# Attention after the token stage: where ScalarE empties the shared transpose bank, and what VectorE does first in a slot

## The chip, the cores and the metric

One Trainium2 chip; the kernel runs on all 8 cores. Two cores share a sequence of 512 tokens and each computes the token and attention stages for the whole sequence; the later block is split over them. The time is the device time of the slowest core in microseconds. In a core, TensorE (PE) multiplies, VectorE (DVE), ScalarE (ACT) and GpSimd (POOL) do the rest, and SyncE (SP) issues DMAs. Each engine works through its own instructions in order and waits at semaphores for the others.

## The reference, cut to what matters

```python
h = _L0_tok_ref(x, Wq, Wk)                        # token stage, four layers
h = h + _L0_attn_ref(_layernorm(h), wq, ...)      # the stage that changes
h = h + _L0_ffn_ref(_layernorm(h), ...)           # block: attention and 8 experts

# _L0_attn_ref, 16 query heads, 2 key heads of 32 columns, 512 tokens
q = apply_rope((x @ wq.T + bq).reshape(b, l, 16, 32))
k = apply_rope((x @ wk.T + bk).reshape(b, l, 2, 32))
v = (x @ wv.T + bv).reshape(b, l, 2, 32)
scores = einsum('bhgqd,bhkd->bhgqk', q, k) * scale      # causal mask
out = einsum('bhgqk,bhkd->bhgqd', softmax(scores), v)
return out @ wo.T
```

## The kernel before

`attention_stage` goes through four tiles j of 128 tokens, and in each through 16 heads: 64 slots s = 16 j + h. A float32 product is made of three with split operands (`product`, lines 70 to 72: high by low, low by high, high by high), so most tiles have an upper half `_h` (a rounding cast) and a lower half `_l` (the difference).

**In each slot** TensorE computes the scores of head s (L607) into one of two S banks. VectorE (L755) scales, masks, writes them to `Pr` and keeps the row's minimum (`least`; the scale is negative). ScalarE (L693) takes the Exp of it, in place, with the row sum. Three slots later (TURN) TensorE transposes the weights (L613) into one of two T banks, and ScalarE (even heads, L687) or VectorE (odd heads, L761) copies them to `PT`. Every fourth slot the products with V of four heads follow (L624, APPLY = 5). Score s waits for minimum s - 2, the turn of head s for Exp s.

**Steps of the next tile** are laid into these slots by `STEPS`: a step "at" n of tile j runs in slot 16 (j - 1) + n, on whichever engines have a part in it. In tile order: norm (centring on VectorE, L720, at -7), turn (TensorE transposes the tokens into X_bank, L583), turned (ScalarE casts the upper half, L665; VectorE the lower half `XT_l`, L723, semaphore `x_lo`), project (TensorE, at -3, -1, 1, 3), leave (VectorE takes bias and scale out of the banks, L732 to L734; GpSimd turns halves, L551), rope (VectorE, L738 and L740), halve (ScalarE, L671 and L672), lower (VectorE, L745 and L746), and five stacks: TensorE transposes keys (stack 0) or four heads' queries (stacks 1 to 4) into X_bank (L598), and ScalarE copies them to `K_s` (L680) or `Q_s` (L678). Stack i before is made at 12, 14, 16, 18 and 20, and copied a slot later.

**X_bank** is one bank that three uses share: the token transposes, the stacks, and the "spread" at the end of a tile, in slot 16 j + 19: GpSimd widens the reciprocals of the row sums (L560), TensorE transposes them into X_bank (L632), and ScalarE copies them to `spread` (L698). Each use waits for the copy of the one before it (`free`). After the spread, in slot 16 j + 21 (SPLIT), VectorE scales the output (L773), ScalarE casts its upper half (L703), GpSimd makes the lower half (L564), and from slot 16 j + 23 on TensorE multiplies with Wo (ft_Y_bank, four slots); VectorE adds it to H (L776) in slot 16 j + 27 and takes its moments.

**Beside this** the weights of the next stage are halved in pieces, three per tile, in slots 7, 10 and 15 of each 16: VectorE casts (L878), GpSimd subtracts (L882, some 2.4 us).

**Order within a slot.** `slots` calls for each s first the steps (`project`) and then `slot(s)`. So on VectorE a step of the slot is ahead of its minimum, and on ScalarE a copy that belongs to slot s is ahead of the weight copy and the Exp of s, but behind the Exp of s - 1. An engine that waits in a step holds up all that follows on it.

Of the kernel before, what the change touches and what calls it, by code (L numbers as in the profile page):

```python
# [403 lines left out]
def attention_stage(nc, H, const, eps, eps_ok, weights, moments, moments_out, first, blk):  # L404
# [20 lines left out]
    STACKS = 1 + HQ // SIDE  # L425


    STEPS = {("norm", 0): -7, ("turn", 0): -6, ("turned", 0): -5, ("leave", 0): 4, ("rope", 0): 7, ("halve", 0): 8, ("lower", 0): 9}
    STEPS |= {("project", t): 2 * t - 3 for t in range(DT)}
    for i, at in enumerate(range(12, 12 + 2 * STACKS, 2)):  # L430
        STEPS |= {("stack", i): at, ("stacked", i): at + 1}
    FIRST = min(STEPS.values())

    EARLY = 7
    BEFORE = ("norm", "turn", "turned", "project")

    BLK = (7, 10, 15)

# [4 lines left out]
    with ExitStack() as ctx:  # L443
# [43 lines left out]
        def turned_to(w):  # L487
            return PT[w // SIDE % 2][:, 0:w // HQ + 1, w % SIDE]

        def turned_from(w):  # L490
            return T_bank[w % 2][:, 0:width(w)].rearrange("p (k n) -> p k n", n=P)
# [10 lines left out]
        def tile_at(s, step):  # L502

            g = group_at(s - step)
            return g // GROUPS if g is not None and g % GROUPS == GROUPS - 1 else None

        def slots(slot, project):

            for s in range(FIRST - HQ, U + APPLY + ADD + 1):
                for j in range(QT):  # L510
                    for (step, i), at in STEPS.items():
                        early = EARLY if j == 1 and step in BEFORE else 0
                        if (j or step not in BEFORE) and s == (j - 1) * HQ + at - early:
                            project(j, step, i)
                if s >= 0:
                    slot(s)
# [53 lines left out]
        def _(pe):  # L570
# [70 lines left out]
                    mm.then_inc(wo_done, 1)  # L641

            def slot(s):
                if s < U:
                    score(s)
                if 0 <= s - TURN < U:
                    turn(s - TURN)
                if (f := group_at(s)) is not None:
                    apply(f)
                if (j := tile_at(s, SPREAD)) is not None:  # L650
                    spread_out(j)
                for g in range(GROUPS):
                    if (j := tile_at(s, OUT + g)) is not None:
                        out(j, g)
# [4 lines left out]
        def _(act):  # L659
# [20 lines left out]
                        act.copy(K_s[:, :, bass.ts(j, P)], X_bank[:, 0:HKV * P].rearrange("p (h n) -> p h n", h=HKV)).then_inc(st_out, 1)  # L680

            def slot(s):
                if 0 <= s - TURN < U and (s - TURN) % 2 == 0:
                    w = s - TURN
                    act.wait_ge(pt_done, w + 1)
                    act.wait_ge(pv_done, max(w // SIDE - 1, 0))
                    act.copy(turned_to(w), turned_from(w)).then_inc(pt_even, 1)  # L687
                if s < U:
                    j, h = divmod(s, HQ)
                    n, one = width(s), slice(s % NP, s % NP + 1)  # L690
                    act.wait_ge(s_masked, s + 1)
                    act.wait_ge(rden_ok, max(j - 1, 0))
                    act.activation(Pr[s % NP][:, 0:n], Pr[s % NP][:, 0:n], ACT.Exp, bias=least[:, one], scale=-1.0, accum_out=den[:, j % 2, h:h + 1])\  # L693
                       .then_inc(p_done, 1)
                if (j := tile_at(s, SPREAD)) is not None:
                    act.wait_ge(r_done, j + 1)
                    act.wait_ge(o_lo, j)
                    act.copy(spread[:], X_bank[:]).then_inc(r_out, 1)  # L698
                if (j := tile_at(s, SPLIT)) is not None:
                    act.wait_ge(o_norm, j + 1)  # L700

                    act.wait_ge(proj_done, min(j + 3, QT))
                    act.copy(O_h[:].rearrange("p g n -> p (g n)"), O_n[:]).then_inc(o_hi, 1)  # L703
# [5 lines left out]
        def _(dve):  # L709
# [4 lines left out]
            def project(j, step, i):  # L714
                heads = lambda x: x.rearrange("p (h c) -> p h c", c=DH)
                if step == "norm":
# [1 line left out]
                    if j >= 2:  # L718
                        dve.wait_ge(st_lo, j)
                    dve.tensor_scalar(XN, H[:, j], mv[:, j, 0:1], None, ALU.subtract).then_inc(centred, 1)  # L720
                if step == "turned":
                    dve.wait_ge(x_hi, j)
                    dve.tensor_tensor(XT_l[:].rearrange("p t n -> p (t n)"), X_bank[:], XT_h[:].rearrange("p t n -> p (t n)").bitcast(F32),  # L723
                                      ALU.subtract).then_inc(x_lo, 1)
# [22 lines left out]
                       .then_inc(st_lo, 1)  # L747


            def slot(s):  # L750
                if s < U:
                    n = width(s)
                    dve.wait_ge(s_done, s + 1)
# [3 lines left out]
                if 0 <= s - TURN < U and (s - TURN) % 2:  # L757
                    w = s - TURN
                    dve.wait_ge(pt_done, w + 1)
                    dve.wait_ge(pv_done, max(w // SIDE - 1, 0))  # L760
                    dve.tensor_copy(turned_to(w), turned_from(w)).then_inc(pt_odd, 1)  # L761
                if (j := tile_at(s, INVERT)) is not None:
                    dve.wait_ge(p_done, (j + 1) * HQ)

                    dve.wait_ge(widened, max(j - 1, 0))
                    dve.reciprocal(rden[:, j % 2], den[:, j % 2]).then_inc(rden_ok, 1)
# [10 lines left out]
                    dve.wait_ge(added, j + 1)  # L777
                    moments_out.take(dve, H, j)

            slots(slot, project)  # L780


class Moments:
# [1008 lines left out]
```

## Time and profile before

| | |
|---|---|
| median of 3 runs | 488.74 us (487.93 to 489.35) |
| the profiled execution | 489.27 us |
| its span on the slowest core (5) | 487.2 us; all cores 482.2 to 487.2 |
| attention stage, 107 to 236 us: PE busy | 92.9 us |
| ... DVE, ACT, POOL busy | 83.8, 72.4, 42.6 us |
| granted TensorE clock, mean of the span | 0.926 |

The slots 0 to 63 run from 118 to 222 us. Busy time of an engine counts its instructions but not what it waits; a wait is given with the instruction that ended it. A line of a timeline is one instruction, or a run of equal ones (x4), with its start and the time from its start to its end; TensorE's instructions overlap.

### The profile page before, as it was taken

To read this page: it belongs to the slowest core of one execution; us is meant where nothing else is said; L and a number is where in the kernel's file an instruction comes from. 1 tells how busy PE (TensorE), PEld (TensorE's weight loads), DVE (VectorE), ACT (ScalarE), POOL (GpSimd) and SP (SyncE) were. 2 spreads that over 40 slices of the span, in tenths; PEclk is the share of its full clock that TensorE was granted. 3 is DMA by queue.
4 is the path that set the end of the run, shared out by engine and by line. 5 is a ranking of instruction groups with operands and counts; after the bars stand their busy time and mean duration, and the time that the engine had idled before them with its cause. 6 is when DMAs were issued, how large, how long until landed. Compare 5 with 4: busy or idle time off the path is not lost. (4 is left out here: it accounts for less than half of the span.)

```text
span 487.2 us, 7380 instructions; the slowest of 8 cores (482.2 to 487.2 us)
## 1 busy us (share of the span) xinstructions
PE 388.0 (80%) x2496; PEld 327.4 (67%) x2496; DVE 294.6 (60%) x688; ACT 238.0 (49%) x547; POOL 165.4 (34%) x108
## 2 busy tenths in 40 slices
PE   0699999757587877785299997768799959989995
PEld 0688988646474655564178785557588749979994
DVE  2455665743748688574565686698977635952333
ACT  2377775324565666755023444777455432553430
POOL 0255663001344333243002231195400000777850
PEclk9999999997578999999669999789999987889999
DMA  8900000009600000000420000590000009774001
GB/s 215 302 23 1 1 1 0 1 5 297 218 1 1 2 1 0 3 1 1 105 89 0 2 2 0 158 326 17 1 1 1 1 8 281 254 230 134 3 0 43
DMA packets 25060, 33.29 MB, mean 68 GB/s; under 512 B 4672, under 2 KB 15168, under 8 KB 24896
## 3 DMA queue, kind: packets, MB, share of 16 engines
q1 hardware_dynamic: 25024, 32.83, 21.7%
q8 instruction: 20, 0.33, 0.3%
q14 instruction: 16, 0.13, 0.1%
HBM read 32.30 MB, written 0.52 MB: 67 GB/s over the span
## 5 line engine op out<-in xcount | busy, mean ns | idle before, releaser
L693 ACT ACTIVATE at_Pr<-at_Pr,at_least 128x128 f32<-128x128 f32 (+3 forms) x64 | 36.0, 563 | 31.5 <-DVE at_least L755 31.0
L755 DVE CUSTOM_DVE_ANT_0 at_Pr<-at_S_bank,all_mask 128x128 f32<-128x128 f32 (+3 forms) x64 | 31.0, 487 | 30.0 <-PE at_S_bank L607 29.4
L1473 POOL TENSOR_TENSOR ew_Wd_l<-ew_Wd_in,ew_Wd_h 128x1024 fp32r<-128x1024 f32 x8 | 19.9, 2483 | 69.5 <-ACT ew_Wd_h L1463 69.5
L882 POOL TENSOR_TENSOR bw_W_l<-bw_W_in,bw_W_h 128x1024 fp32r<-128x1024 f32 x12 | 28.5, 2373 | 42.3 <-DVE bw_W_h L878 42.3
L1468 POOL TENSOR_TENSOR ew_W_l<-ew_W_in,ew_W_h 128x2048 fp32r<-128x2048 f32 x7 | 32.3, 4616 | 15.2 <-ACT ew_W_h L1458 15.2
L165 POOL TENSOR_TENSOR tok_E_l<-all_H,tok_E_h 128x512 fp32r<-128x512 f32 x16 | 21.3, 1333 | 45.3 <-ACT tok_E_h L325 24.6
L1342 ACT ACTIVATE ba_Pr<-ba_Pr,ba_least 128x256 f32<-128x256 f32 (+1 forms) x32 | 19.8, 618 | 26.2 <-DVE ba_least L1378 26.1
L613 PE MATMUL at_T_bank<-all_ident,at_Pr 128*128 128x128 f32 x160 | 29.5, 285 | 1.1 <-DVE at_PT L761 0.6
L1384 DVE TENSOR_SCALAR ba_Pr<-ba_Pr,ba_rden 128x256 f32<-128x256 f32 (+1 forms) x32 | 29.0, 908 | 0.0
L70 PE MATMUL bp_bank<-bw_W_h,bp_XT_l 128*128 128x512 f32 x64 | 26.8, 419 | 0.6 <-DVE bp_XT_l L1143 0.6
L1300 PE MATMUL ba_T_bank<-all_ident,ba_Pr 128*128 128x128 f32 x96 | 17.0, 287 | 12.8 <-DVE ba_PT_l L1388 12.4
L72 PE MATMUL bp_bank<-bw_W_h,bp_XT_h 128*128 128x512 f32 x64 | 26.0, 406 | 0.0
L607 PE MATMUL at_S_bank<-at_K_s,at_Q_s 128*128 128x128 f32 (+3 forms) x64 | 25.2, 404 | 0.9 <-DVE at_least L755 0.8
L71 PE MATMUL bp_bank<-bw_W_l,bp_XT_h 128*128 128x512 f32 x64 | 25.9, 405 | 0.0
L1300 PEld LDWEIGHTS ba_T_bank<-all_ident,ba_Pr 128*128 128x128 f32 x96 | 11.1, 144 | 19.7 <-DVE ba_Pr L1384 15.2
L992 POOL TENSOR_TENSOR bp_rs<-bp_q_raw,bp_sin 128x128 f32<-128x128 f32 x16 | 8.5, 559 | 45.4 <-DVE bp_q_raw L1171 43.3
L1282 POOL TENSOR_TENSOR bw_W_l<-bw_W_in,bw_W_h 128x1024 fp32r<-128x1024 f32 x8 | 19.0, 2410 | 13.5 <-ACT bw_W_h L1356 13.5
L70 PE MATMUL ft_Q_bank<-tok_W_h,tok_ET_l 128*128 128x256 f32 x64 | 20.7, 323 | 3.6 <-issue 2.6
L613 PEld LDWEIGHTS at_T_bank<-all_ident,at_Pr 128*128 128x128 f32 x160 | 20.4, 143 | 4.4 <-issue 1.5
L70 PE MATMUL ex_G_bank<-ex_X_h,ew_W_l 128*128 128x256 f32 x64 | 20.6, 322 | 3.2 <-POOL ew_W_l L1468 1.8
L598 PE MATMUL at_X_bank<-all_ident,at_stack 128*128 128x128 f32 x72 | 12.3, 291 | 13.1 <-ACT at_Q_s L678 4.9
L1595 ACT CAST ex_A_h<-ex_hidden 128x512 fp32r<-128x512 f32 x8 | 5.0, 619 | 36.3 <-PE ex_Y_bank L72 25.9
(269 smaller groups left out, 1364.4 us busy)
## 6 DMA issues: line engine op xcount, KB each, us to landing
bw_W_in<-in_blk_w SPq DMA_DIRECT2D x6, 1024.0 KB, 15.1
bw_W_in<-in_blk_wo SPq DMA_DIRECT2D x8, 512.0 KB, 9.7
ew_W_in<-in_wg SPq DMA_DIRECT2D x8, 512.0 KB, 6.8
ew_W_in<-in_wu SPq DMA_DIRECT2D x8, 512.0 KB, 8.3
ew_Wd_in<-in_wd SPq DMA_DIRECT2D x8, 512.0 KB, 8.9
tok_W_in<-in_tok_w SPq DMA_DIRECT2D x1, 1536.0 KB, 14.1
aw_W_in<-in_attn_w SPq DMA_DIRECT2D x1, 1280.0 KB, 16.9
bp_norm<-in_blk_norm SPq DMA_DIRECT2D x1, 1280.0 KB, 7.6
```

What stands on the lines that cost most here:

```text
L70: pe.matmul(out, a_l, b_h, start=start, stop=False)
L71: pe.matmul(out, a_h, b_l, start=False, stop=False)
L72: return pe.matmul(out, a_h, b_h, start=False, stop=stop)
L165: pool.tensor_tensor(E_l[level % 2][:, j], H[:, j], E_h[level % 2][:, j].bitcast(F32), ALU.subtract).then_inc(enc_lo, 1)
L607: pe.matmul(S_bank[w % 2][:, 0:n], Q_s[:, w % RING], K_s[:, h // G, 0:n], start=True, stop=True).then_inc(s_done, 1)
L613: mm = pe.transpose(T_bank[w % 2][:, bass.ts(k, P)], Pr[w % NP][:, bass.ts(k, P)], ident[:])
L693: act.activation(Pr[s % NP][:, 0:n], Pr[s % NP][:, 0:n], ACT.Exp, bias=least[:, one], scale=-1.0, accum_out=den[:, j % 2, h:h + 1])\
L755: dve.tensor_tensor_reduce(out=Pr[s % NP][:, 0:n], in0=S_bank[s % 2][:, 0:n], in1=mask[:, SEQ - n:SEQ], scale=-SCALE, scalar=-MASKED, op0= ...
L882: pool.tensor_tensor(self.piece(self.W_l, i), self.piece(self.W_in, i), self.piece(self.W_h, i).bitcast(F32), ALU.subtract).then_inc(self. ...
L1300: mm = pe.transpose(T_bank[w % 2][:, bass.ts(k, P)], Pr[w % NP][:, bass.ts(k, P)], ident[:])
L1384: dve.tensor_scalar(Pr[w % NP][:, 0:n], Pr[w % NP][:, 0:n], rden[:, one], None, ALU.mult).then_inc(p_norm, 1)
L1468: engine.tensor_tensor(lo[:], raw[:], hi[:].bitcast(F32), ALU.subtract).then_inc(self.lo, 1)
```

## The change

ScalarE casts the token tile ("turned") in the slot in which TensorE transposes it, a slot earlier, and VectorE's lower half becomes a step of its own ("left") in the slot where it was. Each stack is copied out of X_bank in the slot in which it is made, ahead of that slot's weight copy and Exp, in place of a slot later. The stacks are made at 12, 14, 16, 20 and 23, so that the spread (slot 16 j + 19, which is 19 for the next tile) lies between stacks 2 and 3. The spread's transposes and its copy move to the head of their slot. On VectorE a new function `lead` runs ahead of the steps: it holds the minimum and, for odd heads, the copy of the turned weights, which were in `slot` behind the steps. No instruction is added or taken away.

```diff
--- before.py
+++ after.py
@@ -425,14 +425,14 @@
     STACKS = 1 + HQ // SIDE
 
 
-    STEPS = {("norm", 0): -7, ("turn", 0): -6, ("turned", 0): -5, ("leave", 0): 4, ("rope", 0): 7, ("halve", 0): 8, ("lower", 0): 9}
+    STEPS = {("norm", 0): -7, ("turn", 0): -6, ("turned", 0): -6, ("left", 0): -5, ("leave", 0): 4, ("rope", 0): 7, ("halve", 0): 8, ("lower", 0): 9}
     STEPS |= {("project", t): 2 * t - 3 for t in range(DT)}
-    for i, at in enumerate(range(12, 12 + 2 * STACKS, 2)):
-        STEPS |= {("stack", i): at, ("stacked", i): at + 1}
+    for i, at in enumerate((12, 14, 16, 20, 23)):
+        STEPS |= {("stack", i): at, ("stacked", i): at}
     FIRST = min(STEPS.values())
 
     EARLY = 7
-    BEFORE = ("norm", "turn", "turned", "project")
+    BEFORE = ("norm", "turn", "turned", "left", "project")
 
     BLK = (7, 10, 15)
 
@@ -504,9 +504,11 @@
             g = group_at(s - step)
             return g // GROUPS if g is not None and g % GROUPS == GROUPS - 1 else None
 
-        def slots(slot, project):
+        def slots(slot, project, lead=None):
 
             for s in range(FIRST - HQ, U + APPLY + ADD + 1):
+                if lead and s >= 0:
+                    lead(s)
                 for j in range(QT):
                     for (step, i), at in STEPS.items():
                         early = EARLY if j == 1 and step in BEFORE else 0
@@ -641,14 +643,14 @@
                     mm.then_inc(wo_done, 1)
 
             def slot(s):
+                if (j := tile_at(s, SPREAD)) is not None:
+                    spread_out(j)
                 if s < U:
                     score(s)
                 if 0 <= s - TURN < U:
                     turn(s - TURN)
                 if (f := group_at(s)) is not None:
                     apply(f)
-                if (j := tile_at(s, SPREAD)) is not None:
-                    spread_out(j)
                 for g in range(GROUPS):
                     if (j := tile_at(s, OUT + g)) is not None:
                         out(j, g)
@@ -680,6 +682,10 @@
                         act.copy(K_s[:, :, bass.ts(j, P)], X_bank[:, 0:HKV * P].rearrange("p (h n) -> p h n", h=HKV)).then_inc(st_out, 1)
 
             def slot(s):
+                if (j := tile_at(s, SPREAD)) is not None:
+                    act.wait_ge(r_done, j + 1)
+                    act.wait_ge(o_lo, j)
+                    act.copy(spread[:], X_bank[:]).then_inc(r_out, 1)
                 if 0 <= s - TURN < U and (s - TURN) % 2 == 0:
                     w = s - TURN
                     act.wait_ge(pt_done, w + 1)
@@ -692,10 +698,6 @@
                     act.wait_ge(rden_ok, max(j - 1, 0))
                     act.activation(Pr[s % NP][:, 0:n], Pr[s % NP][:, 0:n], ACT.Exp, bias=least[:, one], scale=-1.0, accum_out=den[:, j % 2, h:h + 1])\
                        .then_inc(p_done, 1)
-                if (j := tile_at(s, SPREAD)) is not None:
-                    act.wait_ge(r_done, j + 1)
-                    act.wait_ge(o_lo, j)
-                    act.copy(spread[:], X_bank[:]).then_inc(r_out, 1)
                 if (j := tile_at(s, SPLIT)) is not None:
                     act.wait_ge(o_norm, j + 1)
 
@@ -718,7 +720,7 @@
                     if j >= 2:
                         dve.wait_ge(st_lo, j)
                     dve.tensor_scalar(XN, H[:, j], mv[:, j, 0:1], None, ALU.subtract).then_inc(centred, 1)
-                if step == "turned":
+                if step == "left":
                     dve.wait_ge(x_hi, j)
                     dve.tensor_tensor(XT_l[:].rearrange("p t n -> p (t n)"), X_bank[:], XT_h[:].rearrange("p t n -> p (t n)").bitcast(F32),
                                       ALU.subtract).then_inc(x_lo, 1)
@@ -747,7 +749,7 @@
                        .then_inc(st_lo, 1)
 
 
-            def slot(s):
+            def lead(s):
                 if s < U:
                     n = width(s)
                     dve.wait_ge(s_done, s + 1)
@@ -759,6 +761,8 @@
                     dve.wait_ge(pt_done, w + 1)
                     dve.wait_ge(pv_done, max(w // SIDE - 1, 0))
                     dve.tensor_copy(turned_to(w), turned_from(w)).then_inc(pt_odd, 1)
+
+            def slot(s):
                 if (j := tile_at(s, INVERT)) is not None:
                     dve.wait_ge(p_done, (j + 1) * HQ)
 
@@ -777,7 +781,7 @@
                     dve.wait_ge(added, j + 1)
                     moments_out.take(dve, H, j)
 
-            slots(slot, project)
+            slots(slot, project, lead)
 
 
 class Moments:
```

## Rows read from the trace of the kernel before

**Rows 1.** The waits from 105 to 235 us: waiting line, releaser, us, times, longest.

```profile
ACT at_Pr L693 <- DVE at_least L755: 31.0, 29, 2.9
...
PE ft_Y_bank L70 <- POOL at_XT_l L564: 9.3, 4, 2.9
PE at_X_bank L583 <- DVE at_raw L720: 8.5, 3, 4.1
...
PE at_X_bank L598 <- ACT at_Q_s L678: 4.9, 5, 1.5
...
PE at_X_bank L598 <- DVE at_XT_l L723: 2.8, 2, 1.6
PE at_X_bank L598 <- ACT at_spread L698: 2.7, 3, 1.0
...
PE at_X_bank L598 <- ACT at_K_s L680: 2.4, 2, 2.1
```

**Rows 2.** Timeline, slots 44 to 46: start, us, engine, line, tiles, idle before.

```profile
187.46 0.38 PE L598 MATMUL at_X_bank<-all_ident,at_stack 128*128 128x128 f32 x2
...
190.31 0.56 DVE L755 CUSTOM_DVE_ANT_0 at_Pr<-at_S_bank,all_mask 128x384 f32<-128x384 f32 x1
...
191.52 0.35 ACT L680 CAST at_K_s<-at_X_bank 128x256 fp32r<-128x256 f32 x1
...
192.02 0.63 PE L598 MATMUL at_X_bank<-all_ident,at_stack 128*128 128x128 f32 x4 [2.11 <-ACT at_K_s L680]
...
192.40 0.43 PE L607 MATMUL at_S_bank<-at_K_s,at_Q_s 128*128 128x384 f32 x1
```

**Rows 3.** Timeline, the table load and the first halving on ScalarE.

```profile
118.05 1.28 ACT L693 ACT_TABLE_LOAD   x1
...
127.40 1.03 ACT L671 CAST at_stack<-at_raw 128x1024 fp32r<-128x1024 f32 x1
```

**Rows 4.** Groups by form on ScalarE, 107 to 235 us.

```profile
L693 ACT ACTIVATION_READ_ACCUMULATOR at_Pr<-at_Pr,at_least 128x1 f32 x64 | 12.1, 189 | 0.0
L693 ACT ACTIVATE at_Pr<-at_Pr,at_least 128x512 f32<-128x512 f32 x16 | 11.6, 723 | 6.7 <-DVE at_least L755 6.7
...
L678 ACT CAST at_Q_s<-at_X_bank 128x512 fp32r<-128x512 f32 x16 | 9.1, 566 | 1.1 <-PE at_X_bank L598 1.1
...
L693 ACT ACTIVATE at_Pr<-at_Pr,at_least 128x128 f32<-128x128 f32 x16 | 6.4, 402 | 8.0 <-DVE at_least L755 7.9
L687 ACT COPY at_PT<-at_T_bank 128x512 f32<-128x512 f32 x8 | 4.6, 579 | 2.7 <-PE at_T_bank L613 2.6
```

**Rows 5.** Timeline, L745 alone (slot -7), and slots 24 to 26.

```profile
114.02 1.23 DVE L745 TENSOR_TENSOR at_stack<-at_raw,at_stack 128x1024 fp32r<-128x1024 f32 x1 [1.31 <-ACT at_stack L672]
...
154.41 2.37 POOL L882 TENSOR_TENSOR bw_W_l<-bw_W_in,bw_W_h 128x1024 fp32r<-128x1024 f32 x1 [1.64 <-DVE bw_W_h L878]
...
155.53 2.33 DVE L745 TENSOR_TENSOR at_stack<-at_raw,at_stack 128x1024 fp32r<-128x1024 f32 x1
...
156.84 0.28 PE L607 MATMUL at_S_bank<-at_K_s,at_Q_s 128*128 128x256 f32 x1
...
158.64 0.66 PE L583 MATMUL at_X_bank<-all_ident,at_raw 128*128 128x128 f32 x4 [0.59 <-DVE at_raw L720]
```

**Rows 6.** Timeline of TensorE, slots 48 to 52.

```profile
195.17 0.48 PE L607 MATMUL at_S_bank<-at_K_s,at_Q_s 128*128 128x512 f32 x1
...
200.91 0.63 PE L632 MATMUL at_X_bank<-all_ident,at_rs 128*128 128x128 f32 x4 [1.20 <-ACT at_Q_s L678]
...
202.59 0.63 PE L598 MATMUL at_X_bank<-all_ident,at_stack 128*128 128x128 f32 x4 [1.05 <-ACT at_spread L698]
...
202.97 0.48 PE L607 MATMUL at_S_bank<-at_K_s,at_Q_s 128*128 128x512 f32 x1
```

**Rows 7.** Timeline, the spread of the last tile (slot 67).

```profile
225.44 0.66 PE L632 MATMUL at_X_bank<-all_ident,at_rs 128*128 128x128 f32 x4 [1.45 <-POOL at_rs L560]
```

**Rows 8.** Windows: busy us by engine (count), granted TensorE clock, DMA share, GB/s.

```profile
122.00:127.00 5.00, 3.97 (x22) 3.02 (x22) 3.71 (x16) 3.10 (x14) 1.55 (x2) 0.50 1.01 339
```

## The prediction

> **What bounds the kernel now.** I read the waits of the attention stage first (118 to 222 us for its 64 slots), then its timeline slot by slot, then the ScalarE groups by form. The waits [rows 1] show that no engine is the bound: they wait for each other. ScalarE's Exp stood 31.0 us behind VectorE's minimum. That is not by itself time of the kernel, since TensorE is three slots ahead of the weights it transposes. What counts is where TensorE, which all share, stood: 9.3 us in the output product behind GpSimd's lower half, 8.5 us in the token transposes (L583) behind the centring on VectorE, and 12.8 us in front of the stack transposes (L598): 4.9 for the query copies, 2.4 for the key copy, 2.7 for the copy of the spread, 2.8 for the token tile's lower half. The first three of those four, 10.0 us, are the edit's aim: each is a copy out of X_bank that ScalarE does one slot late, behind an Exp, which is behind a minimum, which is behind whatever VectorE does first.
>
> The clearest case is tile 2's end [rows 2]: TensorE finished the key stack (slot 44) at about 187.85. The copy ran at 191.52, since the Exp of slot 44 waited for its minimum at 190.31. TensorE stood 2.11 us and went on at 192.02.
>
> **The parts, and what each is worth.** Times are from one execution; I follow six stretches and ask at each end how much earlier TensorE is.
>
> *Slots 0 to 10.* Query waits of 1.5 and 1.2 us (in the 4.9 of [rows 1]) go. But VectorE's order changes too: "leave" of tile 1 (slot 4) now stands behind the minimum of its own slot, that behind score 4, and that behind the first turn of weights, which needs Exp 0. Exp 0 gets later: the table load [rows 3] ran at 118.05 while ScalarE had nothing to do; now the copy of slot 0 stands ahead of the Exp, and the load begins when it is over, about 119.4 in place of 118.05. From there to the halving (L671) ScalarE has 1.28 of load, 8 Exps of 0.40 + 0.19, two query copies of 0.57 [rows 4] and three copies of about 0.27, 8.0 us in all: it gets to L671 at 127.4, where it began before [rows 3]. Behind L671 the chain lower, norm, token transposes is the old one, and TensorE waits for it (4.1 of the 8.5). So the removed waits move into that wait. I take -0.2 us; ends: -1.3 (the whole load) and +1.0 (the chain starts by the removed waits earlier, less the load).
> The Trainium skill (ScalarE: Activation LUTs, "What ACT_TABLE_LOAD costs") puts a drain of about 1.4 us beside the 1.3 us load. The row shows the load and nothing of a drain, as ScalarE was idle ahead of it; by the page, the stretch would come to an estimated -1.6 in place of -0.2.
>
> *Slots 10 to 26.* The spread's wait (about 0.9, one of three in [rows 1]) goes; TensorE reaches slot 25 some 0.8 us earlier. There VectorE's new order bites [rows 5]: "lower" (L745) began at 155.53, ahead of the minimum of its slot, but now has to let that minimum pass, which waits for score 25, at 156.84 before and about 156.0 after. Minimum over at 156.5 to 156.8: "lower" starts 1.2 us later than before. Against that, L745 took 2.33 us there and 1.23 us where GpSimd was idle (114.02): it ended 1.08 us after GpSimd's L882 did. Starting after L882's end it needs 1.23, ends at 158.0, and with its second piece (0.28) and the centring (0.49) TensorE's transposes start at about 158.8 in place of 158.64. I take 0.0; ends: +1.1 (the minimum is early enough) and -1.2 (L745 stays at 2.3 us).
> By the Trainium skill (SBUF — State Buffer, "Who interferes with whom") a VectorE instruction with two SBUF inputs and a GpSimd one that reads SBUF lock each other out for a whole instruction. The trace agrees (the 1.08 us behind L882's end). Without such a lock the later start would not be paid back, and the stretch would come to -1.1.
>
> *Token tile's lower half, slots 12 and 28.* TensorE waits for x_lo, 2.8 us in all [rows 1]. ScalarE's part moves a slot ahead, but VectorE's ("left") stands behind the weight cast of the slot before (0.69) and now the minimum of its own: its end moves by -0.3 to +0.5. I take -0.1 in all; ends -0.6 and +1.2.
>
> *Slots 28 to 46.* The key wait of 0.3, the query wait of 0.2 and the spread's of 0.9 go, 1.4 together. "Leave" and "rope" behind their minima keep VectorE as full as it was (about 80% busy here), which takes back some 0.5. I take +0.9; ends 0 and +2.0 (rope and lower cease to hold minima up, too).
>
> *Key stack, slots 44 to 48.* With the copy in slot 44 ahead of the Exp, L680 runs as soon as Exp 43 is over, about 189.5. TensorE's wait of 2.11 goes. Score 46 then waits for minimum 44 (190.31 + 0.55 [rows 2]), 190.9 against about 192.40: +1.5. The next query copy (1.1 us of wait) gives nothing more, as ScalarE is now the later one. Ends +1.0 and +2.6.
>
> *Slots 48 to 52.* From score 48 to score 52 went 7.80 us [rows 6], 1.20 and 1.05 of them waits around the spread, which now runs at the head of slot 51 with the stack of slot 52 behind it. What is left is work. ScalarE has four Exps of 0.72 + 0.19, two weight copies of up to 0.58, one query copy 0.57 and the spread 0.58 [rows 4], 5.9 us; TensorE has less. 7.8 - 5.9 is 1.9; I take +1.9. Ends +1.0 (GpSimd's widening comes late: its L882 of slot 47 stands ahead of it, and TensorE now waits for it with score 51 queued behind) and +2.6.
>
> *Slots 52 to the end.* The fourth stack, now in slot 55, lies ahead of the output product, whose wait for GpSimd (one of the four of 9.3) covers its 0.63 us; without that cover it costs 0.6. After the last minimum the path is GpSimd's: cast, L882, widening, and TensorE waits 1.45 for it [rows 7]. None of it changes, so what is gained by the last minimum arrives whole: 0.0, ends -0.6 and 0. The later stages start from data of this one, their weights landed long before; they shift.
>
> Sum: -0.2 + 0.0 - 0.1 + 0.9 + 1.5 + 1.9 + 0.0 = **4.0 us**. The profiled execution was 489.27 (span 487.2 and 2.1 around it), 0.5 above the median of 488.74: 485.3 for it, **484.7** for the median.
>
> **Rivals.** What a measurement can tell from no change is about 0.3%, 1.5 us.
> (a) *Waits ahead of the turn vanish too.* If the minima come so early that "lower" and "leave" aren't held up, stretches 1 to 4 give 0.5, 1.1, 0.5 and 2.0 and the last two 2.1 and 2.3: 8.5 us, 480.2. For it: 8.5 us of waiting at L583 to draw on, and a TensorE clock of 0.50 in 122 to 127 [rows 8], the 1.2 GHz level, where earlier work would bring faster matmuls back sooner. Against: the chain to L583 isn't shortened by the edit. 0.17.
> (b) *Another engine takes the waits over.* ScalarE now stands at the head of a slot for transposes that TensorE has not yet made, and GpSimd's widening comes late in slots 19, 35 and 51; at about 0.9 each, the gain falls to 1.2: 487.5. That is also the case in which the copies aren't what TensorE waits for. The narrow margin at slot 19 (widening over about as TensorE gets there) speaks for it. 0.19.
> (c) *Slower: VectorE's project steps behind a minimum.* Place: slots 4, 9, 25 and 41, where a minimum waits for a score that TensorE has behind an output or projection product, and "leave" or "lower" wait behind it. Price: 1.3 in slots 0 to 10, 1.2 + 1.1 in slot 25, 0.6 at x_lo, and 1.2 at slot 41: 5.4 us; with the last two stretches at their low ends (2.0) and 1.4 of waits removed, the time is 2.0 longer: 490.7. It decides if score 25 comes later than about 157, so that L745 ends after 159. 0.09.
> The forecast, with gains of 2 to 6.5 us, has 0.55.
>
> **From the cases to the numbers.** Faster by over 0.3% are the forecast, (a) and a little of (b), 0.75 in all; slower by as much is (c), 0.08; the rest, 0.17, is within. The range runs from (a), 480.3, to a gain of 0.6, 488.1: that takes in (b) and leaves (c), and the odd end of (a), out.
>
> **What would show it.** Right: the waits of L598 for L678, L680 and L698 fall from 10.0 to under 3 us; score 48 to score 52 takes about 5.9 us; the Exp's wait for the minimum falls well below 31; L583 still waits 8 us or more; L745 at slot 25 takes near 1.2 us. Wrong, if L583's wait falls (then more is gained), if L632 waits for GpSimd by 2 us or more (b), or if L745 ends later against the scores than before with 2.3 us of length (c).

## The result and the profile after

The kernel takes 483.25 us (482.56 to 484.57), beside 489.05 (487.93 to 490.04; one run more than the 488.74 above) for the kernel before: ratio 0.9889 (0.9865 to 0.9914). That is 5.8 us; 4.0 were forecast, and 484.7 lies 1.5 above the measured median, inside the range of 480.3 to 488.1. Line numbers move with the edit: L598 (stack transposes) is L600, L583 is L585, L632 L634, L745 L747, L693 L699, L678 L680, L680 L682, L755 L757, L607 L609, L882 L886.

The first line of busy times on the page of the kernel after:

```profile
PE 389.1 (81%) x2496; PEld 328.5 (68%) x2496; DVE 291.3 (60%) x688; ACT 238.0 (49%) x547; POOL 164.8 (34%) x108
```

The instructions are as many as before (7380), and TensorE's busy time is nearly what it was (388.0 us before). So is its granted clock from 118 to 222 us, 0.90 in both kernels: the gain isn't the clock's. The waits of the kernel after, 105 to 232 us (waiting line, releaser, us, times, longest), which answer to [rows 1]:

```profile
PE at_X_bank L585 <- DVE at_raw L722: 10.9, 3, 5.7
...
ACT at_Pr L699 <- DVE at_least L757: 8.4, 12, 1.4
...
PE at_X_bank L634 <- POOL at_rs L562: 2.1, 3, 1.4
...
PE at_X_bank L600 <- ACT at_Q_s L680: 1.3, 2, 0.8
...
PE at_X_bank L600 <- ACT at_spread L688: 1.0, 3, 0.4
```

The three waits for copies out of X_bank were 10.0 us; two are left with 2.3 and that for the key copy is no longer listed. Exp's wait for the minimum fell from 31.0 to 8.4. Two of TensorE's waits grew: L585, for the centring behind "lower", from 8.5 to 10.9, and L634, for GpSimd's widening, from 1.4 (one wait, [rows 7]) to 2.1.

The stage is best followed by the start of the scores, from the timeline of the profiled core, in us behind score 0:

| score | 10 | 26 | 44 | 48 | 52 | 63 |
|---|---|---|---|---|---|---|
| before | 14.07 | 40.49 | 69.04 | 76.61 | 84.41 | 101.46 |
| after | 13.90 | 40.69 | 67.91 | 73.93 | 79.24 | 96.25 |
| median of 8 cores before, after | 14.07, 14.16 | 40.53, 40.68 | 69.09, 67.90 | 76.65, 73.91 | 84.46, 79.22 | 101.50, 96.25 |

The stage is 5.2 us shorter on the profiled core and in the median, so 5.2 of the 5.8 us are here. The other 0.6 can't be put down to the change: within one execution score 0 starts up to 2.4 us apart on the eight cores, in both kernels, and the time is that of the slowest. For the experiments I therefore go by the 64 scores (from the start of score 0 to the start of score 63) first and by the kernel's time second.

Nothing is gained up to score 26. From 26 to 63 it is 5.4 us. Timeline of the kernel after, slots 44 to 52, for [rows 2] and [rows 6]:

```profile
188.42 0.35 ACT L682 CAST at_K_s<-at_X_bank 128x256 fp32r<-128x256 f32 x1
...
188.92 0.63 PE L600 MATMUL at_X_bank<-all_ident,at_stack 128*128 128x128 f32 x4
...
189.87 0.44 PE L609 MATMUL at_S_bank<-at_K_s,at_Q_s 128*128 128x384 f32 x1 [0.33 <-DVE at_least L757]
...
192.54 0.48 PE L609 MATMUL at_S_bank<-at_K_s,at_Q_s 128*128 128x512 f32 x1
...
195.86 0.66 PE L634 MATMUL at_X_bank<-all_ident,at_rs 128*128 128x128 f32 x4 [0.41 <-POOL at_rs L562]
...
197.47 0.63 PE L600 MATMUL at_X_bank<-all_ident,at_stack 128*128 128x128 f32 x4 [0.27 <-ACT at_spread L688]
...
197.85 0.48 PE L609 MATMUL at_S_bank<-at_K_s,at_Q_s 128*128 128x512 f32 x1
```

The key copy ran right behind Exp 43, at 188.42, and TensorE transposed the next stack at 188.92, with no wait listed. From score 48 to score 52 went 5.31 us in place of 7.80.

### The profile page after: what moved, and what is told of

Same layout as the page of the kernel before. It is cut to its first block and busy times, and to the rows that moved or that the text cites. A ratio compares the mean times of both kernels' runs of the same rounds, so it can differ in the third digit from the quotient of the medians.

```text
span 481.6 us, 7380 instructions; the slowest of 8 cores (474.6 to 481.6 us)
## 1 busy us (share of the span) xinstructions
PE 389.1 (81%) x2496; PEld 328.5 (68%) x2496; DVE 291.3 (60%) x688; ACT 238.0 (49%) x547; POOL 164.8 (34%) x108
## 5 line engine op out<-in xcount | busy, mean ns | idle before, releaser
L757 DVE CUSTOM_DVE_ANT_0 at_Pr<-at_S_bank,all_mask 128x128 f32<-128x128 f32 (+3 forms) x64 | 30.7, 488 | 28.9 <-PE at_S_bank L609 28.7
L886 POOL TENSOR_TENSOR bw_W_l<-bw_W_in,bw_W_h 128x1024 fp32r<-128x1024 f32 x12 | 28.5, 2374 | 41.6 <-DVE bw_W_h L882 41.6
L699 ACT ACTIVATE at_Pr<-at_Pr,at_least 128x128 f32<-128x128 f32 (+3 forms) x64 | 36.0, 562 | 8.8 <-DVE at_least L757 8.4
L609 PE MATMUL at_S_bank<-at_K_s,at_Q_s 128*128 128x128 f32 (+3 forms) x64 | 25.1, 403 | 1.6 <-DVE at_least L757 1.6
L1382 DVE CUSTOM_DVE_ANT_0 ba_Pr<-ba_S_bank,sm_mask 128x256 f32<-128x256 f32 (+1 forms) x32 | 17.7, 552 | 8.0 <-PE ba_S_bank L72 7.7
```

The source lines that it names most:

```text
L609: pe.matmul(S_bank[w % 2][:, 0:n], Q_s[:, w % RING], K_s[:, h // G, 0:n], start=True, stop=True).then_inc(s_done, 1)
L757: dve.tensor_tensor_reduce(out=Pr[s % NP][:, 0:n], in0=S_bank[s % 2][:, 0:n], in1=mask[:, SEQ - n:SEQ], scale=-SCALE, scalar=-MASKED, op0= ...
L886: pool.tensor_tensor(self.piece(self.W_l, i), self.piece(self.W_in, i), self.piece(self.W_h, i).bitcast(F32), ALU.subtract).then_inc(self. ...
```

## The experiments

The 64 scores on the profiled (slowest) core, their median over 8 cores, and the kernel's time as a ratio to the kernel before:

| run | what | 64 scores, us | median | ratio to before |
|---|---|---|---|---|
| before | | 101.46 | 101.50 | |
| after | | 96.25 | 96.25 | 0.9889 (0.9865 to 0.9914) |
| e1_scalar | after, VectorE's order as before | 93.35 | 93.31 | 0.9839 (0.9812 to 0.9867) |
| e2_vector | before, VectorE's new order | 104.75 | 104.64 | 1.0059 (1.0033 to 1.0085) |
| e3_places | after, old places | 103.80 | 103.80 | 1.0014 (0.9991 to 1.0038) |
| e4_table | after, early table load | 94.00 | 94.04 | 0.9793 (0.9768 to 0.9819) |
| e5_both | e1, early table load | 94.03 | 94.00 | 0.9861 (0.9819 to 0.9903) |
| e6_leave | after, leave first | 92.88 | 92.91 | 0.9839 (0.9813 to 0.9864) |
| e7_lower | after, lower and norm first | 96.72 | 95.20 | 0.9876 (0.9824 to 0.9929) |
| e8_pieces | e5, other slots for the pieces | 90.45 | 90.44 | 0.9748 (0.9717 to 0.9779) |
| e9_late | e1, copies a slot late | 94.97 | 95.00 | 0.9885 (0.9856 to 0.9913) |
| e10_own | e1, old places | 97.73 | 97.77 | 0.9919 (0.9889 to 0.9949) |
| e11_three | e6, early load, other slots | 88.53 | 89.23 | 0.9755 (0.9729 to 0.9781) |
| e12_four | e11, lower and norm first too | 87.59 | 87.78 | 0.9724 (0.9697 to 0.9752) |

### The two halves

Theory X has the gain come from the bank: stacks spread out and copied in their own slots. Theory M has it come from the minimum ahead of VectorE's other steps.

**e1_scalar** takes VectorE's new order back out of the kernel after:

```diff
-            def lead(s):
+            def slot(s):
                 if s < U:
                     n = width(s)
                     dve.wait_ge(s_done, s + 1)
...
-
-            def slot(s):
                 if (j := tile_at(s, INVERT)) is not None:
...
-            slots(slot, project, lead)
+            slots(slot, project)
```

> ScalarE's half alone: copies in their own slot, stacks at 12, 14, 16, 20 and 23, the spread at the head of its slot; VectorE does its steps ahead of the minimum, as before. Theory X (the copies out of X_bank are what TensorE stood for): score 0 to score 63 takes about 97 us (101.5 before, 96.2 after), the kernel about 484; Exp still waits some 25 us for the minimum. Theory M (the minimum first is what pays, as ScalarE's wait for it fell from 31.0 to 8.4 us): at least 99.5 us for the 64 scores, the kernel 487 or more.

93.35 us: 8.1 less than before and 2.9 less than after; theory X had said 97, and 25 us of waiting for Exp. That wait:

```profile
ACT at_Pr L699 <- DVE at_least L757: 15.8, 15, 2.9
```

Exp waits nearly twice as long for the minimum as in the kernel after, 15.8 against 8.4, and the stage is shorter. The kernel's ratio is 0.9839, but its median, 482.98, is hardly lower than the 483.25 of after, and the two ratios' intervals overlap: that the whole kernel is faster than after isn't shown, only that the stage is. One core of the profiled execution took 480.5 us and the other seven 473.8 to 479.2, and the time is that of the slowest.

**e2_vector** is the kernel before with `lead`:

```diff
-        def slots(slot, project):
+        def slots(slot, project, lead=None):
...
+                if lead and s >= 0:
+                    lead(s)
```

> VectorE's half alone, on the kernel before: minimum and odd weight copy ahead of the steps; ScalarE's copies a slot late as before. Theory X: Exp's wait for the minimum falls to under 15 us, but L598 still waits 8 us or more for the copies: 64 scores in 100.5 to 101.5 us, the kernel 488 to 489. Theory M: 98 us or less, the kernel 485.5 or less.

104.75 us, 3.3 more than before, and the kernel 0.6% slower. Theory X had said as before or up to 1 us less, and under 15 us of waiting for Exp. Its waits:

```profile
ACT at_Pr L695 <- DVE at_least L757: 29.0, 27, 4.3
...
PE at_X_bank L600 <- ACT at_Q_s L680: 4.9, 5, 1.5
...
PE at_X_bank L600 <- ACT at_spread L700: 2.7, 3, 1.0
...
PE at_X_bank L600 <- ACT at_K_s L682: 2.1, 1, 2.1
```

The waits for the copies are nearly as before, 4.9, 2.7 and 2.1, and even Exp's wait is not much shorter (29.0). So putting the minimum first costs 3.3 us on the old kernel and 2.9 on the new one. Theory M falls. Theory X stands in that ScalarE's half, copies and places together, brings the gain; neither theory had a price on VectorE's order.

### Where the new order costs

**e6_leave** and **e7_lower** let some steps ahead of `lead` again:

```diff
+    AHEAD = ("leave",)        # e7_lower: ("lower", "norm")
...
+                here = [(j, step, i) for j in range(QT) for (step, i), at in STEPS.items()
+                        if (j or step not in BEFORE) and s == (j - 1) * HQ + at - (EARLY if j == 1 and step in BEFORE else 0)]
+                ahead = [x for x in here if lead and x[1] in AHEAD]
+                for x in ahead:
+                    project(*x)
                 if lead and s >= 0:
                     lead(s)
...
+                for x in here:
+                    if x not in ahead:
+                        project(*x)
```

> As after, but VectorE does leave ahead of the minimum of its slot (slots 4, 20, 36); rope, lower, left and norm stay behind it. If leave behind the minimum is what the order costs in slots 0 to 10: score 10 is 1.3 to 1.5 us earlier than in after (as in e1_scalar, 12.4 us behind score 0 in place of 13.9), the 64 scores take 94.3 to 95.0 us. If it is rope or lower: score 10 stays at 13.9.

92.88 us, 3.4 less than after, where 94.3 to 95.0 was expected: all that the order costs and a little more. But only 0.6 of it is there at score 10 (13.26 for 13.90; 1.3 to 1.5 were expected). The other 0.9 by which e1_scalar is ahead there is, by the traces, rope's: in e6_leave it stands behind minimum 7, which waits for its score,

```profile
124.42 0.29 DVE L761 CUSTOM_DVE_ANT_0 at_Pr<-at_S_bank,all_mask 128x128 f32<-128x128 f32 x1 [0.71 <-PE at_S_bank L613]
...
124.63 0.75 DVE L744 TENSOR_TENSOR at_raw<-at_raw,aw_cos 128x576 f32<-128x576 f32 x1
```

and in e1_scalar it starts 1.1 us earlier against score 0. The rest of the 3.4 comes later: at score 26 e6_leave is 1.7 us ahead of after, at score 44 3.6.

> As after, but VectorE does lower and norm ahead of the minimum of their slots (9, 25, 41). If in slot 25 the wait for the minimum is what makes L747 start at 156.9 in place of about 154.6: it starts there 2 us earlier, lasts longer again (2.0 to 2.3 us, as GpSimd's L886 still runs, which began at 154.1), and the token transposes of slot 26 come 0.8 to 1.3 us earlier; score 10 unchanged; 64 scores in 95.0 to 95.5 us. If the lock takes all of it back: 96.2.

95.2 us in the median of cores, as expected, but 96.7 on the slowest and on one other core. Those two are 1.5 us behind the others at score 16, and their granted clock from 127 to 142 us was 0.55 and 0.56, that of the other six 0.63 to 0.68. As two cores of after are as far behind there and have caught up by score 63, the clock's part in the 1.5 stays open. Slot 25 on the slowest core:

```profile
154.26 2.39 POOL L890 TENSOR_TENSOR bw_W_l<-bw_W_in,bw_W_h 128x1024 fp32r<-128x1024 f32 x1 [2.09 <-DVE bw_W_h L886]
...
154.89 2.84 DVE L751 TENSOR_TENSOR at_stack<-at_raw,at_stack 128x1024 fp32r<-128x1024 f32 x1
```

"Lower" starts 0.6 us after GpSimd's L890 and lasts 2.84 us; it ends at 157.73, 1.08 behind L890's end. The same 1.08 stands between the two in [rows 5]. On the other six cores "lower" of slot 25 starts 2.1 us earlier than in after, counted from score 0, lasts 2.8 in place of 1.22 and ends 0.5 earlier, and so does score 26 (40.17 for 40.68; 0.8 to 1.3 were expected). So standing beside GpSimd's piece takes back 1.6 of the 2.1.

**e8_pieces** moves the weight pieces (VectorE's cast and GpSimd's L886) to other slots, on e5_both, which is described in the next section:

```diff
-    BLK = (7, 10, 15)
+    BLK = (9, 12, 15)
```

> As e5_both, with the weight pieces in slots 9, 12 and 15 in place of 7, 10 and 15, so that GpSimd's L886 no longer runs beside VectorE's lower (L747). If the two lock each other out: L747 takes 1.23 us in all four tiles (2.3 to 2.4 in three of e1_scalar's), the token transposes of slots 10 and 26 come 1.0 to 1.2 us earlier each, and the 64 scores take 1.5 to 2.2 us less than e5_both. If L747 is long for another reason: it stays at 2.3 and the scores as in e5_both.

90.45 us, 3.6 less than e5_both; 1.5 to 2.2 were expected. "Lower" takes 1.22 us in every tile, and GpSimd's piece comes behind it:

```profile
150.12 1.23 DVE L751 TENSOR_TENSOR at_stack<-at_raw,at_stack 128x1024 fp32r<-128x1024 f32 x1 [0.81 <-ACT at_stack L675]
...
152.61 0.60 PE L586 MATMUL at_X_bank<-all_ident,at_raw 128*128 128x128 f32 x4
...
153.09 2.37 POOL L888 TENSOR_TENSOR bw_W_l<-bw_W_in,bw_W_h 128x1024 fp32r<-128x1024 f32 x1 [5.74 <-DVE bw_W_h L884]
```

Score 10 is 1.3 us earlier than in e5_both and score 26 3.7 us. The shorter "lower" of slots 9 and 25 is 2.3 of that. That the weight cast, too, no longer stands between rope and "lower" is a likely part of the rest and isn't tested alone. Core by core e5_both takes 91.2 to 94.2 us and e8_pieces 89.2 to 90.7.

### The table load

**e4_table** and **e5_both**, on after and on e1_scalar:

```diff
                     act.copy(stack[:, HQ:, 0::2], ...).then_inc(st_hi, 1)
+                    if j == 0:
+                        act.wait_ge(eps_ok, 2)
+                        act.activation(warm[:], eps[:, 0:1], ACT.Exp)
```

> As after, with one Exp of a single column of eps behind the first halving, so that ScalarE's table load runs while it waits for the first stack. If the late table load costs what was put on it in slots 0 to 10: score 4 comes 1.2 us earlier, and with it leave, halving and the token transposes: L585's wait begins earlier and score 10 is 0.8 to 1.2 us earlier, the kernel about 482.3. If the chain to slot 10 hangs on something else (GpSimd's turn of the halves, the lock behind L886): under 0.3 us at score 10, the kernel as after.

```profile
113.87 1.28 ACT L678 ACT_TABLE_LOAD   x1
...
119.19 0.40 ACT L703 ACTIVATE at_Pr<-at_Pr,at_least 128x128 f32<-128x128 f32 x1
```

Score 4 comes 1.4 us earlier (1.84 for 3.25), score 10 1.4 us, a little more than expected; the 64 scores take 94.00, 2.25 less. The late load, which comes with the copy ahead of Exp 0, was a real cost in the kernel after. Below, the kernel after: the copy of slot 0, the load, Exp 0, Exp 1, the first turn, score 4, minimum 4, "leave" (L734), rope (L740), the halving (L673), GpSimd's piece (L886), "lower" (L747):

```profile
118.89 0.58 ACT L680 CAST at_Q_s<-at_X_bank 128x512 fp32r<-128x512 f32 x1 [0.81 <-PE at_X_bank L600]
...
119.49 1.28 ACT L699 ACT_TABLE_LOAD   x1
...
120.79 0.40 ACT L699 ACTIVATE at_Pr<-at_Pr,at_least 128x128 f32<-128x128 f32 x1
121.09 0.19 ACT L699 ACTIVATION_READ_ACCUMULATOR at_Pr<-at_Pr,at_least 128x1 f32 x1
121.19 0.39 ACT L699 ACTIVATE at_Pr<-at_Pr,at_least 128x128 f32<-128x128 f32 x1
...
121.33 0.33 PE L615 MATMUL at_T_bank<-all_ident,at_Pr 128*128 128x128 f32 x1 [1.21 <-ACT at_Pr L699]
...
121.86 0.31 PE L609 MATMUL at_S_bank<-at_K_s,at_Q_s 128*128 128x128 f32 x1
...
122.20 0.29 DVE L757 CUSTOM_DVE_ANT_0 at_Pr<-at_S_bank,all_mask 128x128 f32<-128x128 f32 x1 [1.74 <-PE at_S_bank L609]
...
122.63 0.74 DVE L734 SCALAR_TENSOR_TENSOR at_raw<-ft_Q_bank,at_rstd,aw_bias 128x512 f32<-128x512 f32 x1
...
125.30 0.76 DVE L740 TENSOR_TENSOR at_raw<-at_raw,aw_cos 128x576 f32<-128x576 f32 x1 [0.47 <-POOL at_rs L553]
...
126.88 1.05 ACT L673 CAST at_stack<-at_raw 128x1024 fp32r<-128x1024 f32 x1 [0.99 <-DVE at_raw L742]
...
127.53 2.35 POOL L886 TENSOR_TENSOR bw_W_l<-bw_W_in,bw_W_h 128x1024 fp32r<-128x1024 f32 x1 [2.34 <-DVE bw_W_h L882]
...
128.16 2.80 DVE L747 TENSOR_TENSOR at_stack<-at_raw,at_stack 128x1024 fp32r<-128x1024 f32 x1
```

Up to "leave" each of these waits for the one ahead, but for Exp 1, which the first turn doesn't need; rope waits for GpSimd's turn of the halves, which waits for "leave". Behind rope comes the weight cast that releases GpSimd's piece, and "lower" ends 1.08 us behind that piece. In e1_scalar, whose load is as late, "leave" doesn't wait in that chain, and the token transposes are at 130.26:

```profile
119.52 1.28 ACT L699 ACT_TABLE_LOAD   x1
...
120.42 0.74 DVE L734 SCALAR_TENSOR_TENSOR at_raw<-ft_Q_bank,at_rstd,aw_bias 128x512 f32<-128x512 f32 x1
...
130.26 1.11 PE L585 MATMUL at_X_bank<-all_ident,at_raw 128*128 128x128 f32 x4 [4.27 <-DVE at_raw L722]
```

> ScalarE's half with VectorE's order of before (as e1_scalar), and the early table load of e4_table. If the two causes are separate and add up (2.9 us from VectorE's order, 2.25 from the load, of 96.25 in after): 64 scores in about 91.1 us. If both act on one chain, leave to token transposes in slots 4 to 10, they overlap: without the minimum ahead of it, leave no longer waits for the first Exps, so the load matters little: about 93 us, as e1_scalar (93.35). I hold the second likelier for half of it: 92 to 93.

94.03 us on the profiled core, 0.7 more than e1_scalar and above both cases. Score 10 is 0.5 us earlier than in e1_scalar (11.86 for 12.39) on all eight cores. Five cores then take 4.0 us from score 26 to score 28 and end at 94.0 to 94.2; three take 3.0 and end at 92.9, 92.8 and 91.2. The windows of core 0 (92.9) and of the profiled core 1 (busy us by engine, granted clock, DMA share, GB/s):

```profile
155.00:161.00 6.00, 3.40 (x35) 2.71 (x36) 5.19 (x14) 2.80 (x9) 2.34 (x1) 1.00 0.01 1
155.00:161.00 6.00, 3.58 (x13) 2.99 (x13) 3.95 (x10) 1.82 (x6) 1.45 (x1) 0.72 0.00 1
```

So the lead is lost where TensorE was partly at its 1.2 GHz level, and two of the three other cores have the 92 to 93 that was expected. The third has 91.2, which is the 91.1 of costs that add up. That the load matters little with "leave" free holds for seven of the eight cores; more isn't shown.

### Places or copies

**e3_places** is the kernel after with the stacks and the spread where they were before; **e10_own** is that without `lead`; **e9_late** is e1_scalar with the copies of the stacks a slot late, while the spread's copy stays at the head of its slot. The token tile's cast stays in its new slot in all three. The moves of the spread are left out here:

```diff
-    for i, at in enumerate((12, 14, 16, 20, 23)):
+    for i, at in enumerate((12, 14, 16, 18, 20)):       # e3_places, e10_own; spread at the slot's end
-        STEPS |= {("stack", i): at, ("stacked", i): at}
+        STEPS |= {("stack", i): at, ("stacked", i): at + 1}    # e9_late
```

> As after, but the stacks at 12, 14, 16, 18 and 20 and the spread at the end of its slot, where both were before; each copy is still in its own slot and the minimum first. This takes away what the stretch from score 48 to score 52 got (7.8 to 5.3 us). If the place of the spread is what gave it: 7.3 to 7.8 us for that stretch, 64 scores in about 99 us, the kernel about 486. If the copies in their own slot gave it: 5.3 to 6 us, 64 scores in 96.5 us, the kernel as after.

103.80 us, 2.3 more than before. From score 48 to score 52 it takes 7.03: the place is most of what that stretch gained. But the rest is worse than either case said. Next to e10_own below (97.73), which lacks only VectorE's order, the order costs 6.1 us here in place of 2.9, and some 1.5 of that come with the clock. Windows around the spread in slot 51 (busy us by engine, granted clock, DMA share, GB/s):

```profile
196.00:203.00 7.00, 5.05 (x53) 3.97 (x53) 4.78 (x14) 6.84 (x19) 2.93 (x2) 1.00 0.01 2
203.00:207.00 4.00, 3.66 (x34) 2.73 (x35) 1.39 (x3) 1.60 (x4) 0.00 (x0) 0.59 0.01 4
```

After a wait of 1.75 us for the spread's copy the granted clock was 0.59 over 4 us, so most of them were at the 1.2 GHz level; from score 52 to 56 went 8.20 us in place of 6.69 in both kernels. That holds for all eight cores of e3_places. The wait alone doesn't bring it: in e10_own every core has the same wait of 1.75 us there, and only three of its eight cores have the lower clock.

> ScalarE's half (e1_scalar, 93.35 us for the 64 scores) with each stack copied a slot later again, at 13, 15, 17, 21 and 24; the places of stacks and spread stay the new ones. If the places are what e1_scalar gains: 64 scores in 93.5 to 95.5 us. If the copy in its own slot is: the waits of L600 for L680 and L682 come back (about 5 us), 98 us or more. I expect between, 96 to 98: the spread's 2.5 us of slots 48 to 52 stay gained, the key stack's 2 us are lost.

94.97 us, better than expected. Its waits for copies:

```profile
PE at_X_bank L600 <- ACT at_Q_s L680: 2.9, 5, 1.1
...
PE at_X_bank L600 <- ACT at_K_s L682: 2.4, 2, 2.1
...
PE at_X_bank L600 <- ACT at_spread L688: 1.4, 3, 0.8
```

The key copy's 2.1 us are back (44 to 48 takes 7.57 us, as before), the spread's stay away (48 to 52: 5.33). The waits for the stacks' copies are 4.0 us longer than in e1_scalar (5.3 for 1.3), the stage only 1.6.

> The other half of e1_scalar alone: each copy in its own slot, stacks at 12, 14, 16, 18 and 20 and the spread at the end of its slot as before, VectorE's order as before. If own-slot copies alone gain: 96 to 98 us for the 64 scores. If they need the places (as e3_places, which came to 103.8 with VectorE's new order, suggests): 100 to 101.5 us, so nothing.

97.73 us: own-slot copies alone do gain, 3.7 us, where I had leaned to nothing. The spread's wait is longer than before, 4.1, since the last stack directly behind it waits for a copy at the end of its slot:

```profile
PE at_X_bank L600 <- ACT at_spread L700: 4.1, 3, 1.7
```

Three of its cores took 99.0 us and five 97.6 to 97.8. Those three took 8.2 us from score 52 to score 56, the five 6.7. Cores 2 and 5 around that stretch (their score 52 starts at 199.3 and 197.4):

```profile
197.00:202.00 5.00, 3.25 (x42) 2.53 (x41) 1.98 (x6) 3.26 (x10) 0.00 (x0) 1.00 0.02 5
197.00:202.00 5.00, 5.00 (x44) 3.91 (x44) 2.65 (x7) 1.88 (x4) 0.00 (x0) 0.66 0.01 3
```

With VectorE's old order the four corners are 101.46 (neither), 97.73 (copies), 94.97 (places), 93.35 (both): the places are worth 6.5 us alone and 4.4 on top, the copies 3.7 alone and 1.6 on top. "Places" takes in the spread's copy at the head of its slot. The two values "alone" both contain the token tile's earlier cast, which no run has by itself. So cut, the copies of the stacks in their own slot are the smaller half.

### Together

**e11_three** is e6_leave with the early table load of e4_table and the pieces of e8_pieces; **e12_four** lets two more steps go ahead:

```diff
-    BLK = (7, 10, 15)         # e6_leave
+    BLK = (9, 12, 15)         # e11_three
...
-    AHEAD = ("leave",)                     # e11_three
+    AHEAD = ("leave", "lower", "norm")     # e12_four
```

> As after, with leave ahead of the minimum (e6_leave, 92.9 us), the early table load and the pieces in slots 9, 12 and 15. If the three add up as they did on e1_scalar (pieces 3.6 us on e5_both, the load nothing where leave is free): 64 scores in 89.0 to 90.5 us, the kernel 475 to 477. If the minimum first and the pieces work against each other: 91 or more.

> As e11_three, with lower and norm ahead of the minimum as well. With L886 out of the way the lock can't take back what an earlier L747 gains (2.8 us long in e7_lower, where the stage got 0.5 slower): if the wait for the minimum was still in its way, the token transposes of slot 26 come up to 1 us earlier and the 64 scores take 0.5 to 1.0 us less than e11_three. If VectorE now stands in lower for the halving and holds the minimum up: 0 to 1 us more.

88.53 and 87.59 us on the profiled cores, 89.23 and 87.78 in the median of cores (89.0 to 90.5 were expected for the first). The second is 0.9 or 1.4 less, where 0.5 to 1.0 was expected, and the kernel takes 476.12 us (ratio 0.9724). The 0.5 by which e7_lower is called slower in that expectation is that of its slowest core; in the median it is 1.0 us faster than after. e8_pieces, e11_three and e12_four are all faster than both kernels; their own differences of 1 us in 476 lie within their intervals.

## Why the prediction came out as it did

The forecast of 4.0 us was right in what it aimed at: the waits for the copies fell to 2.3 us, and the three stretches from score 26 to score 52 bring the gain. It was too low by 1.2 us of stage, and its first two stretches come out near their sums by luck.

*Slots 0 to 10* (-0.2, measured +0.17 on the profiled core and -0.09 in the median of cores). The sum is right, its working isn't, in three places. First, I had ScalarE's load, eight Exps and copies set the halving at 127.4. I counted an Exp and the read of its accumulator one after the other, 0.59 us; but Exp 1 starts at 121.19, 0.40 behind Exp 0, as the read overlaps both. That is 1.5 us too much for eight, and indeed ScalarE was done at 125.9, stood idle for 0.99 waiting for rope and halved at 126.88. Second, the halving isn't what sets score 10, before or after. Before, too, "lower" ended 1.08 us behind GpSimd's piece (131.09 and 130.00), and in every run with the pieces in slots 7, 10 and 15, on every core, score 10 starts 4.97 or 4.98 us behind the start of the piece of slot 7. I had used the lock in slot 25 and not in slot 9. The path to score 10 is "leave", GpSimd's turn of the halves, rope, the weight cast, GpSimd's piece, "lower". Third, two larger terms cancel: e1_scalar shows that places and copies gain 1.7 us up to score 10 (12.39 for 14.07), and VectorE's order gives 1.5 of them back, 0.6 by "leave" (e6_leave) and, by the traces, 0.9 by rope behind its minimum. I had named "leave" and priced neither.

The load ran from 119.49 to 120.77 and Exp 0 started at 120.79. The Trainium skill (ScalarE: Activation LUTs, "What ACT_TABLE_LOAD costs") puts a drain of about 1.4 us beside the load; the trace doesn't agree here, as these rows leave 0.02 us for it behind the load, and the copy ahead of it ended 0.02 us before it.

*Slots 10 to 26* (0.0 and -0.1, measured -0.37 on the profiled core and -0.06 in the median). Slot 25 went as worked out:

```profile
154.14 2.37 POOL L886 TENSOR_TENSOR bw_W_l<-bw_W_in,bw_W_h 128x1024 fp32r<-128x1024 f32 x1 [2.09 <-DVE bw_W_h L882]
...
156.21 0.29 PE L609 MATMUL at_S_bank<-at_K_s,at_Q_s 128*128 128x256 f32 x1
...
156.54 0.42 DVE L757 CUSTOM_DVE_ANT_0 at_Pr<-at_S_bank,all_mask 128x256 f32<-128x256 f32 x1 [1.81 <-PE at_S_bank L609]
...
156.89 1.22 DVE L747 TENSOR_TENSOR at_stack<-at_raw,at_stack 128x1024 fp32r<-128x1024 f32 x1
...
158.89 0.66 PE L585 MATMUL at_X_bank<-all_ident,at_raw 128*128 128x128 f32 x4 [1.47 <-DVE at_raw L722]
```

Score 25 at 156.21, minimum 156.54 to 156.97, L747 uncontended behind L886 in 1.22 us, the transposes at 158.89 (158.8 forecast, on a core whose score 0 was 0.05 later). The cost that I took as paid back is only paid back against the old kernel: without VectorE's order (e1_scalar) this stretch takes 0.8 us less than in after, though L747 lasts 2.35 us there. Where L747's addition overlaps GpSimd's piece it ends 1.08 us behind it ([rows 5], e7_lower); where it doesn't, it takes 1.22 (e8_pieces). The Trainium skill (SBUF — State Buffer, "Who interferes with whom") has the port pair that the two engines share as an exclusive lock; the trace agrees, as nearly all of the 1.22 us (1.08) is still to do when the piece ends.

*Slots 26 to 44* (+0.9, measured +1.33): of the right size, but the 0.5 that VectorE's order was to take back isn't there, as e1_scalar gains 1.36 in the same stretch. *44 to 48* (+1.5, measured +1.55) and *52 to the end* (0.0, measured +0.04): as worked out.

*Slots 48 to 52* (+1.9, measured +2.49). Here a term was mis-sized: I let ScalarE's work bound the stretch at 5.9 us; it took 5.31. ScalarE is the bound there:

```profile
192.54:197.85 5.31, 4.63 (x52) 3.53 (x50) 4.05 (x12) 5.16 (x15) 2.94 (x2) 1.00 0.01 3
```

It was busy for 5.16 of the 5.31 us. The 5.9 has the same fault as the 127.4, four reads of 0.19 us counted beside the Exps that they overlap; without them it is 5.2.

The cover named for the fourth stack held: from score 0, score 52 is 5.17 us earlier than before, score 55 only 4.74, score 56 5.18 again.

*The rivals.* (a) didn't come: L585's wait grew to 10.9. Of (b) a trace did: L634 waits 2.1 us for GpSimd in three places, just over the 2 that I had named as its sign, but 1.4 of them are the wait in the last tile that was there before, and the late stretches still gain more than forecast. (c), slower by VectorE's order, has its mechanism shown but not its size: it costs 2.9 us, not 5.4, against gains of 8.1. With the stacks and the spread at their old places it is dearer: e3_places has a stage 2.3 us longer than before, and e2_vector, with no copy moved either, is the one run with a slower kernel. What I missed is that the change is a gain of 8 us and a loss of 3, not a gain of 4 with small change around it.

## What to carry to other kernels

Before an operation is moved to the head of an in-order engine's slot, list what then stands behind its wait: a minimum that waits for a score that waits for a turn that waits for an Exp carries all of that onto the step behind it. A longer wait for one input (Exp's for the minimum, 15.8 us in e1_scalar against 8.4) need not be a loss; here the kernel with the longer wait has the shorter stage. When an engine's work is summed for a bound, take the distance from start to start in the trace, and not the sum of durations, where its instructions overlap. And of a shared bank, ask first how its uses are spread over the slots, then how soon each is copied out.

## What the runs showed of the hardware

VectorE's "lower" (two SBUF inputs, 1.22 us alone), started during GpSimd's piece of 2.4 us, ended 1.08 us behind it in 209 of the 220 cases on all cores of all runs and 1.09 to 1.15 in the rest, and took up to 2.84 us. I had the price in the sum, but not that a shift of two of GpSimd's pieces by two slots, with their casts, brings 3.6 us (e8_pieces, in the median as well).

On ScalarE the read of an Exp's accumulator (0.19 us) overlaps the Exp before it and the one behind it: two Exps of 128 columns start 0.40 us apart, which is the length of one.

In e3_places and on three of e10_own's eight cores the granted clock was 0.59 over 4 us or 0.66 over 5 behind the spread, and the four slots there took 1.5 us more than on cores at full clock with the same wait of 1.75 us ahead. What decides between those cores stays open.
